# Two-layer attention kernel: the packing and placing of the negated maxima

### What is the reference?

```python
# layer 0
scores = jnp.einsum('bhqd,bhkd->bhqk', q, k) / np.sqrt(HD)
scores = jnp.where(causal[None, None], -jnp.inf, scores)
attn_w = jax.nn.softmax(scores, axis=-1)
attn = jnp.einsum('bhqk,bhkd->bhqd', attn_w, v)
x = x + attn @ out_w + out_b
# context product, 8 scan steps (tanh), FFN with gelu, norms, linear layer
...
# layer 1
scores = jnp.einsum('bqhd,bkhd->bhqk', q, k) / jnp.sqrt(HD)
attn = jax.nn.softmax(scores, axis=-1)
out = jnp.einsum('bhqk,bkhd->bqhd', attn, v) @ Wout + bout
# norms, FFN with relu
```

### What does the change do?

The parts of the maxima are held as [tile, part, head], 12 columns for each tile of 128 queries. PE turns these 12 columns once per tile, ACT copies the 12 rows once per sequence into a buffer `mrows`, and SP issues two DMAs, one for the even and one for the odd heads, that place three rows each at rows 48 to 50 of both halves of Qs. The product rows stand at rows 0 to 47, and the max pass reads 48 rows instead of 64. The key pass waits on the DMAs' semaphore. The scheduler gets new durations, a delay PLACE_US of 2.5 us behind each turn, and no longer holds back a sequence's max units behind the copies of an earlier one on the same queries. The clearing of the pads and of both Qs tiles is gone.

```diff
@@ -346,9 +347,9 @@
         nq = u.seqs[entry[1]].nq
         nt = nq // P
         if kind == "split":
-            return [("dve", 0.15, True), ("pool", 1.6, True)]
+            return [("dve", 0.15, True), ("pool", 1.1, True)]
         if kind == "turn_max":
-            return [("pe", PAIRS * nt * 0.06, True), ("act", 2 * copy_us(PAIRS * nq), True)]
+            return [("pe", nt * 0.06, True), ("act", 0.14 + nq / 1170, True)]
         if kind == "evacuate":
             return [("act", copy_us(nq), True)]
         return [("pe", turn_us(nt), True), ("dve", 0.3 + 0.1 * nt, True)]
@@ -413,9 +414,9 @@
                 self.work(entry, us)
             if waits:
                 at = start + us
-        self.done[entry] = at
+        kind = entry[0]
+        self.done[entry] = at + PLACE_US if kind == "turn_max" else at
         self.order.append(entry)
-        kind = entry[0]
         if kind in ("key", "max", "turn_max", "turn_out"):
             self.at = self.next_slot()
             self.released[self.at] = at
@@ -573,46 +573,41 @@
                         t0, t1 = t0 // SHARE, t1 // SHARE
                 heads = scr[layer][side][:, :, t0 * P:t1 * P].rearrange("r (h two) t -> two r h t", two=2)
                 for par in range(2):
-                    r = ROWS * par + MROWS
+                    r = ROWS * par
                     sp.dma_start(slots[side][layer][r:r + PRODUCT_ROWS, g0 * PAIRS:g1 * PAIRS, t0 * P:t1 * P],
                                  heads[par][:, g0 * PAIRS:g1 * PAIRS, :]).then_inc(loaded[layer][n][part], 16)
-
-    def clear_pads(pool):
-        for i in range(2):
-            pool.memset(mparts[i][:, :, :, :], 0.0).then_inc(padded, 1)
+        elif entry[0] == "turn_max":
+            q = entry[1]
+            s = u.seqs[q]
+            sp.wait_ge(max_copied, q + 1)
+            if q in u.after:
+
+                sp.wait_ge(keyed, u.key_last[u.after[q]] + 1)
+            for par in range(2):
+                r = ROWS * par + PRODUCT_ROWS
+                sp.dma_start(Qs[s.layer][r:r + MROWS, s.g * PAIRS:(s.g + 1) * PAIRS, s.q0:s.q0 + s.nq],
+                             mrows[q % 2][par:MROWS * GH:2, 0:s.nq]).then_inc(placed[q % 2], 16)
 
     def clear_maxima(dve):
-        dve.memset(negp[:, :, :, :, 1], 3.0e38).then_inc(cleared, 1)
+        dve.memset(negp[:, :, :, 1, :], 3.0e38).then_inc(cleared, 1)
 
     def gpsimd(pool, entry):
         if entry[0] == "split":
 
             q = entry[1]
             nt = u.seqs[q].nq // P
-            flat = negm[:, q, :, 0:nt].rearrange("p (h two) t -> p h two t", two=2)
-            left = rest[:, :, 0:nt].rearrange("p (h two) t -> p h two t", two=2)
-            to = [mparts[q % 2][:, :, 0:nt, :].rearrange("p h t (two c) -> p h two t c", two=2)[:, :, :, :, s]
-                  for s in range(MROWS)]
-            if q == 0:
-                pool.wait_ge(padded, 2)
+            flat, left = negm[:, q, 0:nt, :], rest[:, 0:nt, :]
+            to = [mparts[q % 2][:, 0:nt, s, :] for s in range(MROWS)]
             pool.wait_ge(joined, q + 1)
             if q >= 2:
                 pool.wait_ge(max_turned, q - 1)
-            for h2 in range(PAIRS):
-                last = pool.tensor_copy(to[0][:, h2], flat[:, h2])
-            last.then_inc(split_part, 1)
+            pool.tensor_copy(to[0], flat).then_inc(split_part, 1)
             pool.wait_ge(split_part, 3 * q + 1)
-            for h2 in range(PAIRS):
-                last = pool.tensor_tensor(left[:, h2], flat[:, h2], to[0][:, h2], ALU.subtract)
-            last.then_inc(split_part, 1)
+            pool.tensor_tensor(left, flat, to[0], ALU.subtract).then_inc(split_part, 1)
             pool.wait_ge(split_part, 3 * q + 2)
-            for h2 in range(PAIRS):
-                last = pool.tensor_copy(to[1][:, h2], left[:, h2])
-            last.then_inc(split_part, 1)
+            pool.tensor_copy(to[1], left).then_inc(split_part, 1)
             pool.wait_ge(split_part, 3 * q + 3)
-            for h2 in range(PAIRS):
-                last = pool.tensor_tensor(to[2][:, h2], left[:, h2], to[1][:, h2], ALU.subtract)
-            last.then_inc(max_split, 1)
+            pool.tensor_tensor(to[2], left, to[1], ALU.subtract).then_inc(max_split, 1)
         elif entry[0] == "key":
             m = u.key_unit[entry[1]][0]
             s = u.step[m]
@@ -648,17 +643,14 @@
         elif entry[0] == "turn_max":
             q = entry[1]
             s = u.seqs[q]
-            act.wait_ge(max_turned, q + 1)
             if q in u.after:
-
-                act.wait_ge(keyed, u.key_last[u.after[q]] + 1)
                 act.wait_ge(lowered, s.g + 1)
                 act.activation(factor[:, s.g], lower[:, s.g], ACT.Exp, scale=SCALE).then_inc(factored, 1)
-            turned = slot(entry)[:, 0, 0:PAIRS * s.nq // 2].bitcast(BF16).rearrange("p (h c) -> p h c", h=PAIRS)
-            for par in range(2):
-                r = slice(ROWS * par, ROWS * par + MROWS)
-                act.activation(Qs[s.layer][r, s.g * PAIRS:(s.g + 1) * PAIRS, s.q0:s.q0 + s.nq], turned[r, :, :],
-                               ACT.Copy).then_inc(max_copied, 1)
+            act.wait_ge(max_turned, q + 1)
+            if q >= 2:
+                act.wait_ge(placed[q % 2], 32 * (q // 2))
+            act.activation(mrows[q % 2][:, 0:s.nq], slot(entry)[0:MROWS * GH, 0, 0:s.nq // 2].bitcast(BF16),
+                           ACT.Copy).then_inc(max_copied, 1)
 
     def vector(dve, entry):
         if entry[0] == "max":
@@ -772,8 +761,9 @@
                 outs = [to[:, par, i * x.w:(i + 1) * x.w] for par in range(2)]
                 for par in range(2):
                     r = ROWS * par
-                    last = pe.matmul(outs[par], Qs[s.layer][r:r + ROWS, s.g * PAIRS + h2, qs:qs + P],
-                                     Ks[s.layer][r:r + ROWS, s.g * PAIRS + h2, x.at:x.at + x.w], start=True, stop=True)
+                    last = pe.matmul(outs[par], Qs[s.layer][r:r + PRODUCT_ROWS, s.g * PAIRS + h2, qs:qs + P],
+                                     Ks[s.layer][r:r + PRODUCT_ROWS, s.g * PAIRS + h2, x.at:x.at + x.w],
+                                     start=True, stop=True)
                 if x.diagonal:
                     for par in range(2):
                         last = pe.matmul(outs[par][:, x.w - P:x.w], ident_bf, mask_neg, start=False, stop=True,
@@ -786,15 +776,15 @@
             w = s.nq - x.lo
             if entry[1] == u.key_first[x.q]:
 
-                pe.wait_ge(max_copied, 2 * (x.q + 1))
+                pe.wait_ge(placed[x.q % 2], 32 * (x.q // 2 + 1))
             slot_free(pe, entry)
             to = slot(entry)
             for i, h2 in enumerate(pairs):
                 for par in range(2):
                     r = ROWS * par
                     last = pe.matmul(to[:, par, i * w:(i + 1) * w],
-                                     Ks[s.layer][r:r + ROWS, s.g * PAIRS + h2, x.kt * P:(x.kt + 1) * P],
-                                     Qs[s.layer][r:r + ROWS, s.g * PAIRS + h2, s.q0 + x.lo:s.q0 + s.nq],
+                                     Ks[s.layer][r:r + KEY_ROWS, s.g * PAIRS + h2, x.kt * P:(x.kt + 1) * P],
+                                     Qs[s.layer][r:r + KEY_ROWS, s.g * PAIRS + h2, s.q0 + x.lo:s.q0 + s.nq],
                                      start=True, stop=True)
             last.then_inc(keyed, 1)
         elif entry[0] == "weigh":
@@ -828,11 +818,10 @@
             nt = u.seqs[q].nq // P
             slot_free(pe, entry)
             pe.wait_ge(max_split, q + 1)
-            turned = slot(entry)[:, 0, 0:PAIRS * nt * P // 2].bitcast(BF16)
-            for h2 in range(PAIRS):
-                for t in range(nt):
-                    n = h2 * nt + t
-                    last = pe.transpose(turned[:, n * P:(n + 1) * P], mparts[q % 2][:, h2, t, :], ident_bf)
+            turned = slot(entry)[0:MROWS * GH, 0, 0:nt * P // 2].bitcast(BF16)
+            for t in range(nt):
+                last = pe.transpose(turned[:, t * P:(t + 1) * P],
+                                    mparts[q % 2][:, t, :, :].rearrange("p s h -> p (s h)"), ident_bf)
             last.then_inc(max_turned, 1)
         elif entry[0] == "turn_out":
             q = entry[1]
```

More of the change, by code:

```diff
@@ L38 @@
 ROWS = 64
-assert MROWS + PRODUCT_ROWS <= ROWS
+KEY_ROWS = PRODUCT_ROWS + MROWS
+assert KEY_ROWS <= ROWS
 GH = 4
@@ L191 @@
 TABLE_US = 1.3
+PLACE_US = 2.5
 LOAD_US = (8.0, 11.0)
@@ L299, in needs @@
         if kind == "max":
-            x = u.max_unit[entry[1]]
-            return [("turn_max", u.after[x.q])] if x.q in u.after else []
+            return []
         if kind == "split":
@@ L529, in attention @@
     pT = [sb(f"pT{i}", [P, GH, BANK]) for i in range(PRING)]
[L530 to L533, removed]
+    negp = sb("negp", [P, nseq, CT, 2, GH])
+    negm = sb("negm", [P, nseq, CT, GH])
+    rest = sb("rest", [P, CT, GH])
+    mparts = [sb(f"mparts{i}", [P, CT, MROWS, GH], BF16) for i in range(2)]
```

(39 more changed lines are left out.)

### What does the profiler show before the change?

One profiled execution on the slowest core, in us unless ns is written; L12 is line 12 of the kernel. 1 busy time (PEld: TensorE's weight loads), 2 busy tenths in 40 slices (PEclk: granted clock), 3 DMA queues, 4 the chain that ended last, 5 costly groups with the idle time before them and its releaser, 6 DMA issues.

```text
span 382.1 us, 7560 instructions; the slowest of 8 cores (373.7 to 382.1 us)
## 1 busy us (share of the span) xinstructions
PE 331.6 (87%) x2899; PEld 142.0 (37%) x2899; DVE 263.8 (69%) x493; ACT 239.3 (63%) x349; POOL 109.7 (29%) x291
## 2 busy tenths in 40 slices
PE   0489799999999997998889888898989889899994
PEld 0264244433433332364444433333433323233352
DVE  3775656777888788868986889978431999960042
ACT  1350057786668996578767651796982578689810
POOL 2698123433312133221352320421120420120020
PEclk9999899999999998999999999999999999999999
DMA  7358660000000000000035040000022000000000
GB/s 151 131 182 192 171 118 2 3 2 2 0 2 2 0 3 3 0 2 0 2 124 127 10 117 2 0 2 2 0 61 68 0 3 2 1 2 2 2 14 14
DMA packets 18867, 14.45 MB, mean 38 GB/s; under 512 B 4624, under 2 KB 18576, under 8 KB 18704
## 3 DMA queue, kind: packets, MB, share of 16 engines
q1 hardware_dynamic: 18256, 13.44, 13.2%
q10 hardware_dynamic: 576, 0.54, 1.1%
HBM read 8.20 MB, written 5.77 MB: 37 GB/s over the span
## 4 chain that ended last, share of the span: by engine, by line
PE 48%; DVE 23%; ACT 12%; issue 8%; DMA 6%; POOL 1%; SPq 1%; POOLq 0%; DVEq 0%; ACTq 0%
DVE l_negp L672 14%; PE ps L821 12%; ACT l_pT L640 6%; PE ps L795 6%; PE ps L759 6%; PE ps L775 6%; PE ps L1279 3%; PE ps L779 3%; DMA x_tm<-in_x 3%; DMA Ks<-scr_k 3%; DVE m_work L902 2%; PE ps L1293 2%; PE ps L1298 2%; ACT Qs L660 2%; PE ps L835 1%
## 5 line engine op out<-in xcount | busy, mean ns | idle before, releaser
L672 DVE TENSOR_REDUCE l_negp<-ps 128x2 f32<-128x1024 f32 (+3 forms) x144 | 163.6, 1162 | 35.3 <-PE ps L779 21.8
L640 ACT ACTIVATE l_pT<-ps 128x1024 f32<-128x1024 f32 (+2 forms) x144 | 135.8, 976 | 33.1 <-PE ps L795 32.5
L821 PE MATMUL ps<-l_pT,vs 128*32 128x256 f32 (+2 forms) x1152 | 86.4, 380 | 1.2 <-ACT l_outT L647 0.7
L775 PE MATMUL ps<-Ks,Qs 64*128 64x512 bf16 (+3 forms) x352 | 57.3, 338 | 7.6 <-DMA Ks<-scr_k 2.6
L795 PE MATMUL ps<-Qs,Ks 64*128 64x256 bf16 (+3 forms) x544 | 54.5, 275 | 7.8 <-DVE l_negp L672 3.5
L759 PE MATMUL ps<-ident_bf 128*128 128x512 bf16 x203 | 55.0, 386 | 2.8 <-ACT l_pT L640 1.3
L660 ACT ACTIVATE Qs<-ps 3x512 bf16<-3x512 bf16 (+1 forms) x48 | 31.5, 656 | 30.5 <-PE ps L835 29.7
L896 POOL TENSOR_TENSOR n_rs<-n_ve,neg_half 128x2 f32<-128x2 f32 (+1 forms) x20 | 15.8, 789 | 95.0 <-DVE n_ve L890 94.9
L602 POOL CAST l_mparts<-l_negm 128x4 bf16<-128x4 f32 (+1 forms) x48 | 9.6, 236 | 103.1 <-DVE l_negm L677 77.5
L623 POOL TENSOR_SCALAR_AFFINE_SELECT l_pT<-l_pT 128x512 f32<-128x512 f32 x32 | 20.2, 636 | 59.9 <-ACT l_pT L640 59.9
L821 PEld LDWEIGHTS ps<-l_pT,vs 128*32 128x32 f32 x1152 | 23.9, 108 | 36.0 <-issue 21.2
(11 more groups left out here) (131 smaller groups left out, 364.9 us busy)
## 6 DMA issues: line engine op xcount, KB each, us to landing
Ks<-scr_k SPq DMA_DIRECT2D x6, 288.0 KB, 7.0
w_sb<-in_w_pack SPq DMA_DIRECT2D x1, 1600.0 KB, 13.3
Qs<-scr_q SPq DMA_DIRECT2D x4, 288.0 KB, 5.9
scr_q<-l_pT SPq DMA_DIRECT2D x2, 384.0 KB, 3.7
scr_k<-l_pT SPq DMA_DIRECT2D x2, 384.0 KB, 6.0
Ks<-scr_k SPq DMA_DIRECT2D x6, 96.0 KB, 3.1
Ks<-scr_k SPq DMA_DIRECT2D x4, 144.0 KB, 2.8
x_tm<-in_x SPq DMA_DIRECT2D x4, 128.0 KB, 6.6
```

Source lines behind the costliest of these rows:

```text
L640: act.activation(dst, src, ACT.Exp, scale=SCALE).then_inc(exped, 1)
L672: dve.tensor_reduce(dst, src, AX_X, ALU.max, negate=True).then_inc(reduced, 1)
L775: last = pe.matmul(outs[par], Qs[s.layer][r:r + ROWS, s.g * PAIRS + h2, qs:qs + P], Ks[s.layer][r:r + ROWS, s.g * PAIRS + h2, x.at:x.at + ...
L821: last = pe.matmul(pv_ps[VCOLS * h:VCOLS * (h + 1), a:a + wide], vs[s.layer][:, x.kt, s.g * GH + h, :], pT[m % PRING][:, h, a:a + wide], s ...
```

### What were the times without the change?

| | before |
|---|---|
| median of three executions | 383.08 us (381.82 to 383.13) |
| span of the profiled execution, slowest core | 382.1 us (cores 373.7 to 382.1) |
| PE busy | 331.6 us (87%) |
| DVE busy | 263.8 us (69%) |
| ACT busy | 239.3 us (63%) |
| POOL busy | 109.7 us (29%) |

### What was predicted before the run?

From 48 us on no engine was taken as full; latencies handed between engines, PE first, set the time. Sum: 383 - 7 (chain) - 4 (freed ACT time) + 5 (waits for placings) = 377 us, range 368 to 390.

### What happened to the run time?

Run time went up by 9.0%.

The changed kernel takes 417.5 us (median of 4 executions, 416.49 to 417.83) against 382.72 us (four executions as well, 381.82 to 383.13); the ratio is 1.090, with a 95% interval of 1.087 to 1.093. It was forecast to be faster, 377 us; it is 35 us slower.

What follows compares the result with a forecast made beforehand.

Steps and rivals of the forecast that it cites:

- The latency from turn to key: From a sequence's turn of maxima to its first key product: about 3.3 us instead of 1.7 us, 24 times.
- the gap is mostly filled: Between turn and key, maxima, weighing and the middle stage mostly fill the wait; charged 0.2 us per sequence, 5 us in all.
- some microseconds: On SP, working in order, a placing behind a layer's stores and loads is late by this; in the range, not the sum.
- 7 us leave the chain: Two thirds of L660's 7.6 us and half of the transposes' 3.8 us on the chain go, 7 us.
- the freed ACT time: ACT loses 21 us of copying; this brings perhaps 4 us more.
- The term of 5 us for the turns: On PE, 56 of the 112 transposes of maxima go, about 5 us.
- my 11: The whole predicted gain: 7 us off the chain plus 4 us from freed ACT time.
- The strongest way to the other side: Keys wait the whole extra 1.6 us, 5 us more behind loads; half of 38 us comes in, 11 go: 391 us; slower 0.21.

### Why was the prediction wrong?

**The main cause of the 35 us** is that the first key product of a sequence now waits for a DMA that SP issues in order behind its other DMAs, instead of for ACT. With that wait alone taken away (and the maxima rows left out of the key products) the kernel took 394.0 us instead of 417.5: 23.5 us, nearly all of it at three places where SP stores and loads a layer's tiles. With the old order of the units put back as well it took 382.8 us: the new plan is the other 11.2 us. What is left over, the cheaper turning and copying, comes to 0.998 (0.995 to 1.001) of the kernel before.

**The latency from turn to key: right for the sequences of 256 queries.** I put 3.3 us against 1.7 us. The chain shows 3.19 (0.22 turn, 0.38 copy, 0.69 for the first of the two issues, 1.76 from the second issue to its landing, and the steps between) against 1.68. But I took the 1.7 us for all 24, and the four sequences of 512 queries had longer copies before: the first of them had 2.7 us from turn to key (48.78 to 51.46 us).

**The step that failed first: that the gap is mostly filled, at 0.2 us for each sequence and 5 us in all, with the queue left to the range.** The waits cost 23.5 us. PE waited 24.9 us in 13 places, and 19.3 of them in three: where SP stores and loads a layer's tiles, which the timeline before shows. At 199.6 us the rows were ready, and eight loads that themselves waited for the stores kept the placing from issuing until 206.3 us; it landed at 211.4. Moving the placings of the two places in layer 1 ahead of their loads, nothing else, gave 404.1 us, so 13.4 us were the place in the queue. The one at the start of layer 0 was issued as soon as its rows were ready, at 50.2 us, and landed only at 57.2, behind the data of loads issued just ahead of it. I had named this delay "some microseconds" and left it out of the sum; it was the largest single term. The filling itself went better than I had it: the other ten waits add up to 5.6 us, but with and without the waits DVE's same instructions drift apart by only 0.4 us outside the three places, and by 22.2 us in them. So nearly all of the 23.5 us are the term that I left out.

**The second step: the plan wasn't in the sum at all.** The diff gives the scheduler a delay of 2.5 us and other durations, and I priced the engines as if the order of their work stood still. The order moved, and the fillers with it: 266 fillers of 75.6 us instead of 203 of 55.0 us. The kernel before, with only that delay told to its plan, took 404.7 us, 22 us more, without one instruction of the change. In the changed kernel without the waits the loss is in the last stretch, behind the last store of layer 1's keys: 111.8 us against 99.3 in the old order, with 10.0 us more of fillers, some 8 us of them on the chain. The delay alone isn't to blame: set to zero in the changed kernel without the waits it gave 397.1 us. In each of the three tries with new numbers the order that came out was worse (394.0, 397.1, 404.7). Whether the fillers or the places of other units make it so stays open.

**The third step: that 7 us leave the chain and the freed ACT time brings 4 us more.** In the kernel's time it brought nothing. ACT lost 22 us of busy time and PE half its turns of maxima, and in the old order without waits the time stayed. Two things stand in the way. The first is that DVE is busy beside the removed pieces. The chain of the kernel before goes through the turn and both copies:

```profile
103.45 1.24 DVE l_negp L672
104.69 0.05 issue
104.74 0.41 PE ps L835 x4
105.15 0.02 issue
105.17 0.59 ACT Qs L660
105.76 0.03 issue
105.78 0.60 ACT Qs L660
106.38 0.05 issue
106.42 0.39 PE ps L795 x4
...
111.03 1.15 DVE l_negp L672
```

With the new instructions in the old order the same stretch goes through DVE, which had been busy beside them:

```profile
102.11 2.36 DVE l_negp L667 x2
104.47 0.61 DVE attn_tm L1170
105.08 0.02 issue
105.10 0.88 DVE n_bst L875 x4
...
109.36 1.14 DVE l_negp L667
```

From the first of these maxima to the last it is 7.58 us before (103.45 to 111.03) and 7.25 us here (102.11 to 109.36). Of the 1.68 us that turn and copies held in the chain, 0.33 us arrived at the end of the stretch; for the rest DVE's own work was as long. Over the whole chain DVE went from 23% to 26%, and the copies, 2% before, are no longer among its lines. The term of 5 us for the turns was too large as well: their busy time fell from 10.4 to 7.2 us, PE's as a whole from 331.6 to 329.7.

The second is the clock, 0.979 and 0.984 on the dies instead of 0.994 and 0.992. DVE's instructions stand in the same order in these two kernels, so their starts can be compared on each of the eight cores. From about 66 to 147 us every core gains 1.5 us. In the next 22 us or so six cores spend more time at 1.2 GHz than in the kernel before and lose 1.3 to 2.9 us; the other two don't, and lose at most 0.1. From there to the end the four whose clock doesn't fall again gain 1.4 to 1.5 us, the other four 0.1 to 0.4. So at an equal clock the cheaper turning and copying are worth some 2.9 us from 66 us on, a quarter of my 11, and on six of the eight cores the lower clock takes most or all of that back. Why the clock falls more often with less work on ACT and PE, no run shows.

**The strongest way to the other side** was named by its mechanism, the extra 1.6 us in each sequence and 5 us behind the loads, at 391 us; its sum of 38 us held only the 24 x 1.6 and halved them, and the waits behind the loads, which cost most, weren't in it. The whole change in the old order shows it undamped: 24 waits, 44.7 us, 440.0 us. It deserved a place in the sum.

### What carries over to other kernels?

Before a short copy is replaced by a DMA, read what stands ahead of it on the issuing queue at each place: a placing behind loads that wait for stores inherits both waits. Here moving two of them ahead gave 13.4 us, while ten short waits for a landing cost 0.4 us together. Where a build-time scheduler orders the work, a change of its numbers can change the order of the whole kernel; run the new instructions in the old order, and the old instructions under the new numbers, before any of it is priced. A share of the chain of waits is no forecast of a saving: where another engine is busy beside the removed piece, the chain goes over to that engine, and here 0.33 of 1.68 us was left.

### What did the runs show of the hardware?

A DMA of 3 KB from one part of the chip's local memory to another landed 1.75 to 1.81 us after the start of its issue, in all 20 cases that stand on the chain of the whole change in the old order; HBM has no part in it. The Trainium skill, "DMA: Bandwidth & Descriptors", section "Anatomy of one DMA — SWDGE (gpsimd) path", puts the fixed cost of a DMA of GpSimd's path at about 2.0 us, whatever its size; these, issued by SP, come out near it. Nearly every issue of a placing took SP 0.69 to 0.76 us (0.9 for the very first), where most loads of a whole tile take 0.43 to 0.46 us.

A placing issued right behind loads took longer in two cases: 6.0 us from the start of its issue at 51.2 us (6 KB; two others of that size took 1.9 us), with the DMA engines busy for 0.83 of that time, and 4.3 us at 207.1 us, with a share of 0.65. A third, at 307.4 us behind eight loads too, took 1.76 us, with a share of 0.30: there the whole delay was the wait for its issue.

PE's waits cost clock as well as time. In the 11.1 us of the longest stall the granted clock fell to 0.70 of full speed in the mean, and to 0.83 in the 10.6 us behind it, though PE was busy for 10.55 of them: part of that stretch ran at 1.2 GHz, the lower of the two levels, the rest at 2.4. This wait of 9.94 us put the kernel back by 10.6 us, and those of 4.52 and 4.82 us by 5.6 and 6.0. By the Trainium skill, "TensorE: Matmul & The Clock Gate", section "HAM oscillation — how this bites in real kernels", gaps in which TensorE waits for data bring its clock down to half rate again and again; the whole change in the old order, with 24 waits, agrees: its clock was 0.88 to 0.90 on the dies, and its span of 441.3 us is 60.0 us over the same order without the waits, where the waits add up to 44.7 us.
